# A gated graph cell on one core: r's products in another order, and two waits at other places

### Which function is being tuned?

```python
hidden = emb[items]                                   # (512, 50, 128), 512 graphs of 50 nodes
input_in  = A[:, :, :50] @ (hidden @ w_in.T + b_in) + b_iah
input_out = A[:, :, 50:] @ (hidden @ w_out.T + b_out) + b_oah
gi = concat([input_in, input_out], axis=2) @ w_ih.T + b_ih
gh = hidden @ w_hh.T + b_hh
i_r, i_i, i_n = split(gi, 3, axis=2);  h_r, h_i, h_n = split(gh, 3, axis=2)
r = sigmoid(i_r + h_r);  z = sigmoid(i_i + h_i)
n = tanh(i_n + r * h_n)
return n + z * (hidden - n)
```

### What does the change do?

The products of r are taken from h first and from u second. The wait for `u_lo` leaves the head of r's products and stands before the sixth of them, the first that reads `u_lo`; at the head there is a wait for `u_hi` in its place. In the first chunk the wait for `setup_done` (the rows `v_rows` are written) moves from before r's products to behind them, where the row products read `v_rows`. The other gates and the aggregation are as they were.

```diff
-            def gate(psum, g, terms, first=True, ends=True):
+            def gate(psum, g, terms, first=True, ends=True, low_of=None):
                 at = slice(g * H, g * H + H)
                 products = []
                 for w, hi, lo in terms:
                     products += [(C_hi[:, w, at], hi), (C_lo[:, w, at], hi), (C_hi[:, w, at], lo)]
                 for n, (w, x) in enumerate(products):
+                    if low_of is not None and n == 5:
+                        pe.wait_ge(u_lo_made, low_of + 1)
                     last = pe.matmul(psum[:, 0:CT], w, x, start=first and n == 0, stop=ends and n == len(products) - 1,
                                      skip_group_check=True)
                 return last
...
                 gate(ps_hn, 2, of_h).then_inc(hn_done, 1)
 
+                if not (number(c) and c < 1):
+                    pe.wait_ge(r_made, c)
+                pe.wait_ge(u_hi_made, c + 1)
+                gate(ps_r, 0, of_h + of_u, ends=False, low_of=c)
                 if number(c) and c < 1:
                     pe.wait_ge(setup_done, 1)
-                pe.wait_ge(u_lo_made, c + 1)
-                if not (number(c) and c < 1):
-                    pe.wait_ge(r_made, c)
-                gate(ps_r, 0, of_u + of_h, ends=False)
                 pe.wait_ge(rs_placed, k + 1)
```

### Where does the old version spend its time?

The page is one execution under the profiler, slowest core; times in us unless marked ns, Lnnn a source line. Parts: engine busy times, 40 slices in busy tenths (PEclk is TensorE's granted clock), DMA queues, the critical chain, the costliest instruction groups (busy, mean ns, idle before and its releaser), DMA issues.

```text
span 472.5 us, 10588 instructions
## 1 busy us (share of the span) xinstructions
PE 453.6 (96%) x3159; PEld 405.4 (86%) x3159; DVE 378.8 (80%) x641; ACT 208.2 (44%) x424; POOL 261.7 (55%) x267
## 2 busy tenths in 40 slices
PE   4699999999999999999999999999999999999993
PEld 3488998899899889889989988998998899899882
DVE  6758888887988888898888889888888988888873
ACT  2243544454454455445435544543544454454341
POOL 5777765655555564665556556555655655654000
PEclk9999999999999999999999999999999999999998
DMA  5543565555455555545555544555554455555114
GB/s 102 79 80 54 90 90 90 85 83 84 67 86 87 89 83 83 79 71 87 85 89 82 84 80 69 91 86 86 84 82 75 73 92 87 85 83 83 20 18 69
DMA packets 218289, 37.49 MB, mean 79 GB/s; under 512 B 213538, under 2 KB 215204, under 8 KB 218276
## 3 DMA queue, kind: packets, MB, share of 16 engines
q1 hardware_dynamic: 206640, 23.26, 36.5%
q0 software_dynamic: 8192, 13.15, 13.4%
q10 hardware_dynamic: 3444, 0.93, 0.9%
HBM read 27.85 MB, written 13.11 MB: 87 GB/s over the span
## 4 chain that ended last, share of the span: by engine, by line
PE 86%; DVE 5%; ACT 3%; issue 3%; DMA 1%; ACTq 1%; DVEq 0%
PE ps_r L632 26%; PE ps_z L632 18%; PE ps_in L632 14%; PE ps_uh L621 13%; PE ps_hn L632 6%; PE ps_r L639 6%; DVE u_lo L517 3%; DVE p_sb L548 2%; PE ps_in L639 2%; ACT hT_hi L322 1%; ACT hT L330 1%; PE ps_z L639 1%; DMA w_hh_sb<-in_L_rec_w_hh_dram 1%; PE ps_in L601 0%; PE ps_r L644 0%
## 5 line engine op out<-in xcount | busy, mean ns | idle before, releaser
L277 POOL DMA_INDIRECT h_nat<-in_L_rec_emb_dram,idx_all x256 | 258.3, 1009 | 170.8 <-PE ps_uh L621 94.8
L360 ACT ACTIVATE r_sb<-ps_r 128x400 f32<-128x400 f32 x64 | 32.3, 505 | 212.9 <-PE ps_r L639 209.8
L541 DVE SCALAR_TENSOR_TENSOR t_sb<-ps_hn,bhn_sb,r_sb 128x400 f32<-128x400 f32 x64 | 40.6, 634 | 58.5 <-ACT r_sb L360 56.9
L621 PE MATMUL ps_uh<-AT,h_nat 64*128 64x150 f32 x1024 | 83.7, 288 | 0.0
L621 PEld LDWEIGHTS ps_uh<-AT,h_nat 64*128 64x128 f32 x1024 | 74.9, 185 | 0.5 <-DMA h_nat<-in_L_rec_emb_dram,idx_all 0.5
L517 DVE TENSOR_TENSOR u_lo<-ps_uh,u_hi 128x800 fp32r<-128x800 f32 x64 | 62.7, 980 | 0.1
L339 ACT ACTIVATE u_hi<-ps_uh 128x800 fp32r<-128x800 f32 x64 | 55.1, 861 | 0.0
L632 PE MATMUL ps_r<-u_hi,C_hi 128*128 128x400 f32 x128 | 51.2, 400 | 2.6 <-DVE v_rows L526 1.8
L632 PE MATMUL ps_in<-u_hi,C_hi 128*128 128x400 f32 x128 | 50.7, 396 | 0.0
L508 DVE TENSOR_TENSOR hT_lo<-hT,hT_hi 128x400 fp32r<-128x400 f32 x64 | 36.9, 576 | 16.1 <-ACT hT L330 16.1
L369 ACT ACTIVATE n_sb<-p_sb 128x400 f32<-128x400 f32 x64 | 34.5, 539 | 30.9 <-DVE p_sb L548 30.9
(11 more groups left out here) (98 smaller groups left out, 981.5 us busy)
## 6 DMA issues: line engine op xcount, KB each, us to landing
out_dram<-oT SPq DMA_DIRECT2D x126, 100.0 KB
A_sq<-in_r_A_dram SPq DMA_DIRECT2D x256, 39.1 KB
h_nat<-in_L_rec_emb_dram,idx_all POOLq DMA_INDIRECT x256, 3.3
w_ih_sb<-in_L_rec_w_ih_dram ACTq DMA_DIRECT2D x1, 384.0 KB, 3.6
out_dram<-oT ACTq DMA_DIRECT2D x2, 100.0 KB
w_hh_sb<-in_L_rec_w_hh_dram ACTq DMA_DIRECT2D x1, 192.0 KB, 4.4
items_sb<-in_r_items_dram SPq DMA_DIRECT2D x1, 100.0 KB, 2.6
w_in_sb<-in_L_rec_w_in_dram ACTq DMA_DIRECT2D x1, 64.0 KB, 3.3
```

The costliest lines, as they stand in the source:

```text
L277: pool.indirect_dma_start(out=h_nat[j][:, t, :], out_offset=None, in_=emb, in_offset=bass.IndirectOffsetOnAxis(ap=idx_all[:, at:at + 1], a ...
L360: act.activation(r_sb[par][:, :], ps_r[:, 0:CT], ACT.Sigmoid).then_inc(r_made, 1)
L541: dve.scalar_tensor_tensor(out=t_sb[par][:, :], in0=ps_hn[:, 0:CT], scalar=bhn_sb[:, 0:1], in1=r_sb[par][:, :], op0=ALU.add, op1=ALU.mult) ...
L621: last = pe.matmul(uh[:, g % 2], h_nat[j][rows, g, :], AT[j // 2][rows, :, at:at + 2, 0:PART], start=True, stop=True)
```

### How long did it take before?

| | |
|---|---|
| time, median of 3 runs | 475.38 us (475.31 to 476.51) |
| profiled execution, its own time | 474.27 us |
| its span | 472.5 us |
| mean granted TensorE clock | 0.992 |
| TensorE products busy | 453.6 us, 96% |
| TensorE weight loads busy | 405.4 us, 86% |
| VectorE busy | 378.8 us, 80% |
| ScalarE busy | 208.2 us, 44% |
| GpSimd busy | 261.7 us, 55% |
| TensorE's share of the chain that ended last | 86% |

### What happened to the run time?

Change in run time: -4.0%.

The changed kernel took 456.84 us (455.19 to 456.89, four runs) against 475.35 us (474.86 to 476.51, four runs) of the kernel before: a ratio of 0.9599, 95% interval 0.9571 to 0.9626, or 18.5 us between the medians. The span of its profiled execution is 455.1 us, 17.4 us less.

What follows compares the result with a forecast made beforehand. TensorE was taken to bound the kernel, busy 96% of the span with 86% of the last chain. 475.4 - 14.5 (starts of r) - 3.2 (first chunk) = 457.7 us, range 454.5 to 463.0.

Steps and rivals of the forecast that it cites:

- its two terms: Start of r in 63 chunks, 14.5 us saved; the first chunk's wait for the bias rows, 3.2 us saved.
- the wait would vanish wholly: At r's start: u's low part is there at 202.86, its first reader would start at 203.7, 0.8 us to spare.
- that term: Start of r in every chunk: 0.60 us where two steps need 0.36, so 0.23 us lost, 14.5 us over 63.
- The first chunk: r's nine products run while VectorE makes the bias rows: 3.3 us less, perhaps 2.5; 3.2 in the sum.
- the row products can start near 21.5: First chunk: row products, at 24.80 us before, start near 21.5 as r's nine run during row making; 3.3 us less.
- the lesser case: First chunk: if the clock falls again, the gain is perhaps 2.5 us instead of 3.3.
- The way to the other side: Mid-r met wait stops the weight load running ahead: 0.54 us replaces 0.32 per chunk, 486 us; chance of slower 0.02.

Runs made afterwards that it cites:

- the order alone: Against the kernel before: r's products take h first, both waits (u's low part, bias rows) stay at r's head; 475.56 us, ratio 1.0011.
- all but the order: The changed kernel with u first again, the wait for u's low part before r's third product, bias rows' wait behind r; 457.61 us, ratio 0.9632 to before.
- the change with the added products: The changed kernel plus nine products with overwritten sum in the idle stretch ahead of hn; 455.21 us, ratio 0.9590 to the kernel before.

### Why was the prediction right, and where a term of it was wrong?

The forecast was 457.7 us, in a range of 454.5 to 463.0; the kernel took 456.84, against 475.35 before. The total came out, but its two terms missed in opposite directions, by 2.1 and by up to 2.4 us.

**The main cause of the measured 18.5 us** is the stall at the start of r in 63 of the 64 chunks: TensorE stood before a wait for u's low part although it had products to do that do not read it: u's first two, and all three of h. It is worth 0.263 us per chunk (6.908 against 6.645 us between the same product of the first and of the last chunk), 16.6 us. With this part alone the kernel took 458.0 us against 475.1, ratio 0.9642 (0.9626 to 0.9658). With the new order of the products alone and the wait left at their head it took 475.6 us, ratio 1.0011: the order gains nothing by itself. With the wait moved to its first reader in the old order, where that is the third product, it took 457.6 us.

**That the wait would vanish wholly** was forecast from its time: u's low part is ready 0.06 us before r used to start, and the new first reader stands five products later, with 0.8 us to spare, of which VectorE might use up 0.2. Right: 0.64 us were left, and no wait for it remains in the list. Moved to the third product the wait was met 0.13 us ahead of the reader's weight load, and still nothing was lost. The Trainium skill, "TensorE: Matmul & The Clock Gate", in "Step-by-step: what each phase is for", says that TensorE pulls a weight load ahead of the products in flight. The traces agree: after the change each load starts with the product before it (196.07 us both), while behind the unmet wait, in the kernel before, load and product started together:

```profile
202.91 0.19 PEld L632 LDWEIGHTS ps_r<-u_hi,C_hi 128*128 128x128 f32 x1 [0.31 <-DVE u_lo L517]
202.92 0.45 PE L632 MATMUL ps_r<-u_hi,C_hi 128*128 128x400 f32 x1
```

**The size of that term**, 14.5 us, was too small; it measured 16.6. The step that failed is the one that took the loss of a single chunk, 0.23 us from the distance of hn's last product to r's second, for the mean. By the two times that it read, 202.60 and 203.20, even that chunk lost 0.60 less 0.36, so 0.24, or 15.1 us over 63. And it was shorter than the mean: the distance is 0.57 to 0.70 us over the 63 chunks, 0.618 in the mean, and 0.365 after the change, so 0.253 us are lost in the mean, 15.9 us. The idle time of the weight load varies in the same way: 0.31 us in that chunk, 0.39 in the one before it and 0.32 in the mean (20.4 / 63); the loss is smaller than it by about 0.07 us. Most of the remaining 0.01 us per chunk is in z's products, for no reason that the runs show.

**The first chunk**, forecast at 3.2 us, gave 0.8 in the pair of traces and about 1.9 by the medians (18.5 less 16.6); its wait moved alone brought 2.5 us, 472.61 against 475.06, with runs anywhere from 0.8 to 4.3 below. The step that failed is "the row products can start near 21.5". The row products are those that add the bias terms, behind r's nine. The step holds only if r runs at the full pace that hn had in the one trace read. The forecast did name a falling clock, but at 0.8 us (2.5 instead of 3.3), and gave it as the lesser case. In the changed kernel's trace the clock stood at 1.2 GHz from about 18 to 25 us: r's nine products took 3.1 us (20.22 to 23.35), the bias rows were ready at 21.59, and now r, not they, held the row products. In the kernel before, about half of the 3.3 us was the clock's and not the wait's. With nine useless products put ahead of hn there, the clock stayed at 2.4 GHz, r's products took 1.8 us behind the same 1.8 us of waiting, and the time fell from 475.1 to 472.55 us. What moving this wait gives depends on the clock. With hn and r at the lower level on both sides it gave 0.8 us of the first chunk (7.31 to 6.49 us from hn to n, everything else being the same); with hn at the upper and r at the lower level on both sides 1.6 (7.44 to 5.83). With both at the upper level at most 2.2 belong to it, and the true figure there is open.

The same page of the Trainium skill, in "What's actually happening", says that the number of products that run at the lower clock before it rises varies from run to run of one kernel. The traces show the like where the clock falls: in identical work ahead of any difference between the kernels, the three products of hn run at 0.18 us in the trace of before and at 0.33 in that of after. And nine runs of the kernel with only the bias rows' wait moved spread over 3.5 us (470.7 to 474.3), with the higher mean clock in the fast ones (0.995 to 0.997 against 0.986). A forecast for this stretch, right behind an idle time, should have been an average over both levels.

**The way to the other side**, that a met wait keeps weight loads from running ahead, at 486 us, did not happen: across the wait in the middle of r the products keep their step of 0.18 us. The 17 us of pauses ahead of the row products are unchanged at 17.1, so the new wait in the middle of r brings no such pause; what makes them stays open.

### What carries over to other kernels?

A wait belongs before the first instruction that reads the data, not at the head of the group that holds it; where the profile shows the same short wait in every turn of a loop, look up which instruction of the group needs it and how long the data have been there by then. A stall of 0.3 us hides in a busy share of 96% and is found in the waits of the weight load; its cost is the change in the period between two like instructions of the first and last turn, taken over all turns, not the gap in one. A stretch near the start that ran at half the clock must not be booked whole as the price of the wait ahead of it: work it out at both levels of the clock, and give the two results as a range.

### What did the runs show of the hardware that was not expected?

A met wait in the middle of a stream of products cost nothing that the trace shows, even where it was met only 0.13 us before the weight load behind it. In the first chunk an idle time of 1.78 us ahead of r was followed by the lower clock in the kernel before, and one of 1.83 us by the upper clock in the same kernel with nine useless products ahead of hn. And of eight traces three (the order alone, all but the order, the change with the added products) show the clock already falling in the first aggregation, at 15 to 17 us, where all kernels still do the same. They are the three in which TensorE had stood idle longest for the gathered h just ahead of that aggregation: 2.39, 1.08 and 2.23 us, against 0.96 at most in the other five. That this idle time brings the clock down is not shown; no run changed it alone.
